# Attention with float32r scores: two heads in the array's row halves, two-bank units, and one generated order of all steps

**Profile.** The page is one execution under the profiler, slowest core; times in us unless marked ns, Lnnn a source line. Parts: engine busy times, 40 slices in busy tenths (PEclk is TensorE's granted clock), DMA queues, the critical chain, the costliest instruction groups (busy, mean ns, idle before and its releaser), DMA issues.

```text
span 443.8 us, 10067 instructions
## 1 busy us (share of the span) xinstructions
PE 402.4 (91%) x2512; PEld 172.8 (39%) x2512; DVE 314.5 (71%) x868; ACT 261.0 (59%) x539; POOL 153.0 (34%) x440
## 2 busy tenths in 40 slices
PE   0969799999998899999999999999999999989985
PEld 0546555445542333333333333333333333334331
DVE  6798786767657678778778787787787788434355
ACT  1244355532534787787787786786786786852220
POOL 7054253423111524514524524524523523400110
PEclk9999899999998999999999999999999999999998
DMA  8400000000003000000000000000000000001002
GB/s 280 157 0 2 0 1 0 3 1 1 1 0 95 2 0 2 3 1 1 0 0 0 0 0 0 0 0 0 0 0 0 0 0 0 2 1 71 24 0 96
DMA packets 5255, 8.28 MB, mean 19 GB/s; under 512 B 368, under 2 KB 1648, under 8 KB 5232
## 3 DMA queue, kind: packets, MB, share of 16 engines
q1 hardware_dynamic: 3888, 7.34, 4.7%
q10 hardware_dynamic: 1344, 0.66, 0.5%
HBM read 5.90 MB, written 2.10 MB: 18 GB/s over the span
## 4 chain that ended last, share of the span: by engine, by line
PE 76%; DVE 14%; issue 5%; ACT 2%; POOL 1%; DMA 1%; DVEq 0%; POOLq 0%
PE bank L960 17%; PE bank L945 16%; PE bank L895 15%; PE bank L821 7%; PE bank L991 6%; PE bank L845 6%; PE bank L916 4%; PE bank L866 3%; DVE xn L636 1%; DVE parts L711 1%; DVE w_qkv L670 1%; DVE xnT L768 1%; PE bank L980 1%; ACT probs L610 1%; PE bank L801 1%
## 5 line engine op out<-in xcount | busy, mean ns | idle before, releaser
L610 ACT ACTIVATE probs<-bank 128x512 f32<-128x512 f32 (+3 forms) x384 | 166.2, 493 | 76.9 <-PE bank L945 73.7
L895 PE MATMUL bank<-kst,qst 96*128 (+4 forms) x384 | 119.6, 330 | 7.3 <-DVE top L670 3.6
L945 PE MATMUL bank<-qst,kst 99*128 (+4 forms) x384 | 120.1, 334 | 1.8 <-ACT probs L610 0.7
L661 DVE TENSOR_REDUCE top<-bank 128x1 f32<-128x512 f32 x128 | 84.1, 686 | 22.2 <-PE bank L895 22.0
L960 PE MATMUL bank<-probs,v_grp 128*32 128x512 f32 (+3 forms) x768 | 82.4, 497 | 1.7 <-POOL probs L505 0.9
L670 DVE CUSTOM_DVE_ANT_0 w_qkv<-bank,causal,top 128x384 f32<-128x384 f32 (+3 forms) x120 | 63.7, 557 | 14.7 <-PE bank L895 12.1
L945 PEld LDWEIGHTS bank<-qst,kst 99*128 (+1 forms) x384 | 34.8, 97 | 91.4 <-issue 46.0
L505 POOL TENSOR_SCALAR_AFFINE_SELECT probs<-probs 128x512 f32<-128x512 f32 x64 | 41.0, 641 | 72.4 <-ACT probs L610 72.2
L670 DVE CUSTOM_DVE_ANT_0 w_qkv<-bank,causal 128x128 f32<-128x128 f32 (+3 forms) x112 | 51.4, 489 | 18.6 <-PE bank L895 11.7
L895 PEld LDWEIGHTS bank<-kst,qst 96*128 (+1 forms) x384 | 37.4, 98 | 51.2 <-issue 29.3
L460 POOL TENSOR_SCALAR top_parts<-top 128x4 bf16<-128x4 f32 x64 | 15.3, 239 | 118.8 <-DVE top L670 118.8
(11 more groups left out here) (72 smaller groups left out, 372.9 us busy)
## 6 DMA issues: line engine op xcount, KB each, us to landing
x_sb<-L_attn_x SPq DMA_DIRECT2D x8, 256.0 KB, 9.5
out<-x_sb SPq DMA_DIRECT2D x8, 256.0 KB, 2.0
w_qkv<-L_attn_Wq SPq DMA_DIRECT2D x1, 1024.0 KB, 8.1
probs<-L_ffn_weight SPq DMA_DIRECT2D x1, 1024.0 KB, 10.5
w_linT<-L_attn_Wo SPq DMA_DIRECT2D x1, 1024.0 KB, 5.3
w_qkv<-L_attn_Wk ACTq DMA_DIRECT2D x1, 256.0 KB, 4.0
w_qkv<-L_attn_Wv ACTq DMA_DIRECT2D x1, 256.0 KB, 6.1
cos_sb<-rope_cos ACTq DMA_DIRECT2D x1, 64.0 KB, 6.5
```

The costliest lines, as they stand in the source:

```text
L610: act.activation(probs[:, i % PROBS, j, 512 - w:512], bank[:, SCORE_BANKS[(i * HG + j) % 3], 0:w], ACT.Exp, scale=SM_SCALE).then_inc(exp_d ...
L661: dve.tensor_reduce(to, bank[:, b, :], AX.X, ALU.max).then_inc(max_taken, 1)
L895: pe.matmul(bank[:, b, 0:n * P], q_rows(KS, g, j, s), k_rows(KS, g, half * SPAN, n), start=True, stop=True).then_inc(max_scored, 1)
L945: pe.matmul(bank[:, SCORE_BANKS[i % 3], 0:w], k_rows(KM, g, kt), q_rows(KM, g, j, SPAN * (b + 1) - w // P, w // P), start=True, stop=True) ...
```

**Starting point.**

| | before |
|---|---|
| time, median of 3 runs | 446.4 us (445.5 to 446.7) |
| span of the profiled execution | 443.8 us, 2.6 us under the median time; it has no time of its own on record |
| mean granted TensorE clock in it | 0.985 |
| PE busy | 402.4 us (91%), 2512 matmuls |
| PEld busy | 172.8 us (39%) |
| DVE busy | 314.5 us (71%), 868 instructions |
| ACT busy | 261.0 us (59%), 539 instructions |
| POOL busy | 153.0 us (34%), 440 instructions |

**Task.**

```python
xn = layernorm(x)                          # x: (1, 1024, 512), float32
q = (xn @ Wq)                              # 32 heads of 16
k, v = xn @ Wk, xn @ Wv                    # 8 groups of 16, shared by 4 heads each
q, k = apply_rope(q, cos, sin), apply_rope(k, cos, sin)
scores = einsum('bhqd,bhkd->bhqk', q, k_h) / sqrt(16)
scores = where(causal, finfo.min, scores)
ctx = einsum('bhqk,bhkd->bhqd', softmax(scores), v_h)
s = ctx.reshape(b, t, 512) @ Wo
w_q = ternary_quantize_groupwise(weight)   # +scale, 0 or -scale by groups of 128
g = silu(xn @ w_q.T)
out = x + s * g
```

**Modification.**

- The score operands are float32r. A q or k value is its float32r rounding plus a float32r rest, and three products of them fill 48 partitions in place of 96. The maximum is split in two parts, which makes 50.
- Two heads of a group sit in partitions 0 to 49 and 64 to 113, so that their matmuls use the two row halves of the array. Their scores go to two neighbouring banks, a unit. There are three units for both passes. Where the scores of a head are at most 256 wide, the unit holds four heads. VectorE and ScalarE each read a whole unit in one instruction.
- The causal mask of the first pass is added by TensorE, with four small bfloat16 matmuls for each pair of heads on the diagonal; a VectorE reduction then takes the maximum, negated.
- q is turned once for each tile, in float32, and kept as `q_high` and `q_low`. The stack of each block of 512 queries and 4 heads is put together by six DMAs. The maxima go through DRAM: one store and two loads for each block.
- All blocks with the first 512 queries come first, then those with the last 512. A function `plan` sorts all steps of all engines into one order each, by readiness and rank with a cost for each step, and the kernel is written out along it, without a loop. Projections, the gating branch and half of the output projection stand between attention's steps.
- Normalisation, and the copy of each merged tile, are on ScalarE. GpSimd adds x in the first 8 of the 12 parts of the end.

```diff
--- before.py
+++ after.py
-NPROD = 6
-KS = NPROD * HD
-KM = KS + 3
+KD = 3 * HD
+KS = KD + 2
+ROW = P // 2
+PAIRS = HG // 2
...
+BLOCKS = [(g, b) for b in range(2) for g in range(NG)]
+NB = len(BLOCKS)
+Q_BUFS = 4
+PROBS = 4
...
+def pairs_of(width):
+
+    return (BOTH,) if 2 * width <= W else range(PAIRS)
...
+TURNS_FOR = {"PE": ("rows", "back", "q_turn", "k_turn", "value", "x_turn", "project", "max", "score", "w_turn", "linear",
+                    "out", "merge"),
+             "ACT": ("deviation", "normalise", "x_out", "v_out", "k_split", "q_out", "k_out", "rows", "drain", "w_out",
+                     "merge", "score", "gate"),
+             "DVE": ("rotate", "k_rest", "q_rest", "invert", "moments", "back", "gate", "join", "finish", "add", "scales", "max",
+                     "signs"),
+             "POOL": ("rope_sum", "split", "mask", "quantise", "add"),
+             "SP": ("fetch", "store", "load", "w_fetch", "x_again", "write")}
+
+
...
+def plan():
...
+def walk(engine, steps):
+    for kind, *args in ORDERS[engine]:
+        steps[kind](*args)
...
-        qst = sb("qst", [KM, NH * T], BF16)
-        kst = sb("kst", [KM, NG * T], BF16)
+        q_high = sb("q_high", [P, DC, T], F32R)
+        q_low = sb("q_low", [P, DC, T], F32R)
+        qst = sb("qst", [P, Q_BUFS, PAIRS, W], F32R)
+        kst = sb("kst", [P, NG, T], F32R)
+        k_parts = sb("k_parts", [P, NG, 2, ROW], F32R)
...
+        def pair_view(b, p, w):
+
+            if p != BOTH:
+                return bank[:, b:b + 2, 0:w].unsqueeze(1)
+            return bank[:, b:b + 2, 0:2 * w].rearrange("p r (q n) -> p q r n", q=PAIRS)
...
+            def load(n):
+                g, b = BLOCKS[n]
+                buf, tokens = n % Q_BUFS, slice(b * W, (b + 1) * W)
+                if n >= Q_BUFS:
+                    sp.wait_ge(scored, scores_through(n - Q_BUFS))
+                sp.wait_ge(low_done, SPAN * (b + 1))
+                for r in range(2):
+                    first = g % (NG // 2) * 2 * HD + r * HD
+                    for slot, part in enumerate((q_high, q_low, q_high)):
+                        to = r * ROW + slot * HD
+                        src = part[first:first + HD, g // (NG // 2):DC:DC // PAIRS, tokens]
+                        sp.dma_start(qst[to:to + HD, buf, :, :].bitcast(F32), src.bitcast(F32)).then_inc(q_in[buf], 16)
+
+            def store(n):
+                buf = n % Q_BUFS
+                sp.wait_ge(row_copied, n + 1)
+                sp.dma_start(m_home[n], m_rows[:, n % 2, :].bitcast(F32)).then_inc(row_stored, 16)
+                sp.wait_ge(row_stored, 16 * (n + 1))
+                rows = m_home[n].rearrange("(r i m) q -> r i (m q)", r=2, i=2)
+                for r in range(2):
+                    to = qst[r * ROW + KD:r * ROW + KS, buf, :, :].bitcast(F32)
+                    sp.dma_start(to.rearrange("p m q -> p (m q)"), rows[r]).then_inc(row_in[buf], 16)
+
...
+            def q_out(t):
+                act.wait_ge(q_turned, t + 1)
+                act.activation(q_high[:, :, t * P:(t + 1) * P], by_chunk(bank[:, MISC_BANK, :]),
+                               ACT.Copy).then_inc(high_done, 1)
...
+            def exponential(n, kt, p):
+                b, r, w = unit_banks("score", n, kt, p), ROUND[n, kt], queries(BLOCKS[n][1], kt)
+                act.wait_ge(scored, SCORE_AT["score", n, kt, p] + 1)
+                if r < PROBS:
+                    act.wait_ge(w_turned, DC)
+                wait(act, valued, r + 1 - PROBS)
+                to = probs[:, r % PROBS, :, W - w:W].rearrange("p (q r) n -> p q r n", q=PAIRS)[:, pair_slice(p)]
+                act.activation(to, pair_view(b, p, w), ACT.Exp, scale=SM_SCALE).then_inc(exp_done, 1)
...
+            def q_rest(t):
                 dve.wait_ge(high_done, t + 1)
-                if t >= 1:
-                    dve.wait_ge(low_done, t)
-                stk = parts[:, t % 2]
-                dve.tensor_tensor(heads(rest[:, :]), heads(roped[:, :]), stk[:, :, 0, :], ALU.subtract).then_inc(rest_done, 1)
-                dve.wait_ge(rest_done, t + 1)
-                q, k = heads(rest[:, 0:D]).unsqueeze(2), heads(rest[:, D:QK]).unsqueeze(2)
-                dve.tensor_copy(stk[:, 0:NH, 3:5, :], q.broadcast_to([P, NH, 2, HD]))
-                dve.tensor_copy(stk[:, NH:QKH, 1:5:3, :], k.broadcast_to([P, NG, 2, HD])).then_inc(mid_done, 1)
+                tile = slice(t * P, (t + 1) * P)
+                dve.tensor_tensor(q_low[:, :, tile], by_chunk(bank[:, MISC_BANK, :]), q_high[:, :, tile],
+                                  ALU.subtract).then_inc(low_done, 1)
...
+            def k_split(t):
                 act.wait_ge(roped_done, t + 1)
-                if t >= 2:
-                    act.wait_ge(stacked, QKH // 8 * (t - 1))
-                stk = parts[:, t % 2]
-                q, k = heads(roped[:, 0:D]).unsqueeze(2), heads(roped[:, D:QK]).unsqueeze(2)
-                act.activation(stk[:, 0:NH, 0:3, :], q.broadcast_to([P, NH, 3, HD]), ACT.Copy)
-                act.activation(stk[:, NH:QKH, 0:4:3, :], k.broadcast_to([P, NG, 2, HD]), ACT.Copy)
-                act.activation(stk[:, NH:QKH, 5:6, :], k, ACT.Copy).then_inc(high_done, 1)
+                wait(act, k_turned, t)
+                k = heads(roped[:, t % 2, D:QK]).unsqueeze(2)
+                for r in range(2):
+                    to = k_parts[:, :, r, 0:2 * HD].rearrange("p g (i d) -> p g i d", d=HD)
+                    last = act.activation(to, k.broadcast_to([P, NG, 2, HD]), ACT.Copy)
+                last.then_inc(k_high, 1)
...
+            def k_rest(t):
+                dve.wait_ge(k_high, t + 1)
+                parts = k_parts[:, :, :, :]
+                k = heads(roped[:, t % 2, D:QK]).unsqueeze(2).broadcast_to([P, NG, 2, HD])
+                dve.tensor_tensor(parts[:, :, :, 2 * HD:KD], k, parts[:, :, :, 0:HD], ALU.subtract).then_inc(k_low, 1)
...
-            def maximum(g, s, half, j, early=False):
-                n, c = tile_no(g, s), chunk_no(g, s, half, j)
-                dve.wait_ge(max_scored, c + 1)
-                if (half, j) == (0, 0):
-                    wait(dve, split_step, (n - 1) * 5)
-                i = (chunks_before(s) + half * HG + j) % 3
-                b = EARLY_BANK if early else MAX_BANKS[i]
-                tiles = s + 1 - half * SPAN
-                to = top[:, s % 2, half, j:j + 1]
-                if tiles > SPAN:
-                    dve.tensor_reduce(to, bank[:, b, :], AX.X, ALU.max).then_inc(max_taken, 1)
-                    return
-                start = LOWEST
-                if half:
-                    dve.wait_ge(max_taken, chunk_no(g, s, 0, j) + 1)
-                    start = top[:, s % 2, 0, j:j + 1]
-                pass_waits(dve, dve_passed)
-                w = tiles * P
-                to_see = seen_early[:, 0:w] if early else seen[:, i, 0:w]
-                dve.tensor_tensor_reduce(to_see, bank[:, b, 0:w], causal[:, SPAN * P - w:], 1.0, start,
-                                         ALU.add, ALU.max, to).then_inc(max_taken, 1)
...
+            def maximum(n, s, p, h):
+                b = unit_banks("max", n, s, p, h)
+                dve.wait_ge(max_scored, MAX_AT["max", n, s, p, h] + 1)
+                wait(dve, split_done, n - 1)
+                to = m_neg[:, n % 2, h, :, :].rearrange("p r (q s) -> p q r s", q=PAIRS)[:, pair_slice(p), :, s % SPAN]
+                dve.tensor_reduce(to, pair_view(b, p, keys(s, h)), AX.X, ALU.max, negate=True).then_inc(max_taken, 1)
...
+            def k_turn(t):
+                pe.wait_ge(k_low, t + 1)
+                unit_free("k_turn", t)
+                for g in range(NG):
+                    at = unit_banks("k_turn", t) * W + g * P
+                    both = k_parts[:, g, :, :].rearrange("p r n -> p (r n)")
+                    last = pe.matmul(banks_flat[:, at:at + P], both, ident_r[:, :], start=True, stop=True)
+                last.then_inc(k_turned, 1)
...
-            def score_for_max(g, s, half, j, early=False):
...
-                n = min(s + 1 - half * SPAN, SPAN)
-                pe.matmul(bank[:, b, 0:n * P], q_rows(KS, g, j, s), k_rows(KS, g, half * SPAN, n),
-                          start=True, stop=True).then_inc(max_scored, 1)
...
+            def score_for_max(n, s, p, h):
+                g, buf, b, w = BLOCKS[n][0], n % Q_BUFS, unit_banks("max", n, s, p, h), keys(s, h)
+                pe.wait_ge(q_in[buf], 96 * (n // Q_BUFS + 1))
+                pe.wait_ge(k_placed, SPAN * (h + 1))
+                unit_free("max", n, s, p, h)
+                diag = diagonal(s, h)
+                for i, q in enumerate(pairs_in(p)):
+                    for r in range(2):
+                        rows = row_half(r, KD)
+                        last = pe.matmul(bank[:, b + r, i * w:(i + 1) * w],
+                                         qst[rows, buf, q, s % SPAN * P:(s % SPAN + 1) * P],
```

(189 more changed lines are left out.)

889 lines of the change are left out of this document (415 added, 474 removed).

**Estimate beforehand.** TensorE was taken to bound the kernel: 198 us of float32 work, 63 of scores and 50 of turns, diagonal matmuls and layout changes make about 310, plus 30 for start, tail and waits: 340 us, range 315 to 385.

**Effect.** Run time went down by 12.3%.

The kernel after takes 391.2 us (median of 4 runs, 389.8 to 400.1), beside 446.0 us for the kernel before on the same chip: a ratio of 0.877, with a 95% interval of 0.874 to 0.881. That is 55 us less, and 51 us more than the 340 us forecast; the range ended at 385.

A forecast was written before the change was run, and what follows sets the result against it.

The forecast's parts named there:

- The direction and the mechanism: Whole kernel: TensorE bounds it, and two heads side by side halve the score stream; faster by over 0.3% with 0.93.
- came off the limit as forecast: VectorE and ScalarE: busy about 255 and 210 us after the change, where 315 and 261 were busy before.
- the sum for TensorE: TensorE's busy time after the change: float32 work, score stream and the remaining small work, about 310 us.
- 198 of float32 work: TensorE's values 82, projections 53, gating branch 32 and output projection 31 us, left as they are, together 198.
- 63 for the score pairs: Both score passes on TensorE: two heads side by side halve 127 us to 63, if float32r streams as fast as bfloat16.
- 50 for turns, the diagonal's matmuls and changes of layout: On TensorE: all turns, the diagonal's small matmuls and changes between array layouts, put at 50 us together.
- 127 were counted for their columns: Score passes before the change: 768 matmuls of 384 columns on average, 0.165 us each, 127 us.
- For start and waits 30 us: Time added to TensorE's 310 us: a start of some 13 us, a tail of about 10, and waits for units.
- whether float32r streams as fast as bfloat16: Score matmuls on TensorE: the condition on which the halved stream takes 63 us.
- The way to the slower side: Score stream: float32r several times slower per column, or row halves one after the other, loads exposed; 530 us; slower 0.06.
- a single factor of two: Score stream: only one of the two factors of two in that slower case; about 400 us, still faster.

**Why the prediction was wrong.**

**The direction and the mechanism were right.** TensorE was the limit before (76% of the chain of waits), and the narrower score stream made the kernel faster, 446.0 to 391.2 us. The main cause of the gain is that two heads' matmuls run in the two row halves of the array at once: their starts are 3 ns apart, and a pair of 512 columns among other pairs takes 242 ns, where one bfloat16 matmul of the same width took 220. From start to next start the score matmuls hold TensorE for 116.3 us in place of 174.5. The turns, without the bfloat16 stacks, save 17 us more, and the new mask matmuls give 22 back; that accounts for 53 of the 56 us between the two spans. With both heads put in one row half, and nothing else changed, the kernel took 529.1 us; in the stretches at full clock it was 54 us slower over three quarters of TensorE's work, so some 70 in all, more than the whole gain, and the rest was a lower granted clock. VectorE (248 us busy) and ScalarE (204) came off the limit as forecast.

**The step that failed is the sum for TensorE.** It was 310 us: 198 of float32 work, 63 for the score pairs, 50 for turns, the diagonal's matmuls and changes of layout. The trace has 355 us busy. Without idle time, the score pairs hold TensorE for 110 us, 47 more than the 63, since 63 was the time of their columns alone; the kernel before already showed more than that: its 768 score matmuls held TensorE for 174.5 us from start to next start, where 127 were counted for their columns. Masks and turns took 58 (19 and 38) where 50 had to pay for the changes as well. The float32 work took 187, as 198 added up busy times that overlap, and this hid 11 us of the miss. For start and waits 30 us were forecast and 33 came.

**What the terms left out is the price of changing the array's layout.** The forecast named the changes inside its 50, but turns and masks alone fill that term, and nobody had counted the changes. The new order puts scores (row halves), values (column groups) and float32 work (whole array) between each other step by step: 351 changes, against 206 before. Each takes 0.11 to 0.22 us by the trace, about 62 us in all against 25 (an estimate from steps of 512 columns). The function `plan` of the kernel after itself adds 0.1 us to its cost for each change, 35 us in all; this could have been read, and it is about half of the measured price. Before's trace didn't warn of it, because its scores used the whole array, like the projections, and passed into them without a gap (0.22 us from a score to the next float32 matmul). Reordering the same instructions so that only 266 changes remain, 86 and not 181 of them between whole array and row halves, took the kernel to 375.1 us: 16 us back, with 18 expected, and as its clock was higher, the order's own share is between 9 and 16. With 398 changes it took 415.3 us; 11 of the 24 us more were busy TensorE, 13 were waits from the poorer order.

Of the 47 us that the score pairs took too much, up to 29 are their own part of these changes (159 first pairs at 0.097 us and 159 last ones at 0.084), and some 6 the 242 ns in place of 220 for a pair of 512, in proportion for the others. The rest was not taken apart; narrow pairs are in it, which took 0.11 to 0.15 us for 128 columns among other pairs, where columns alone give 0.055. These are estimates from the trace.

**The second part is float32r's weight loads.** The forecast asked whether float32r streams as fast as bfloat16, and it nearly does (a pair among pairs takes 242 ns, and 218 in bfloat16, loads included). But a load of 128 columns takes 187 ns in float32r and 93 in bfloat16, and it shows where it is not hidden: the first pair after a change takes 339 ns with float32r and 226 with bfloat16, same order. The kernel before had float32 loads of 190 to 206 ns beside 97 for bfloat16, so the question could have been asked. All score tiles in bfloat16 gave 362.5 us, 29 less; 4 of these are the turns of k, and the DMAs carry half the bytes, which was not tried apart. The two parts share the load behind a change, and their gains don't add: together they gave 357.4 us, where TensorE's share of the chain had fallen to 62% and VectorE's had risen to 17%.

**The way to the slower side** was priced at 530 us for four times the stream, with 400 for a single factor of two, and did not happen: the halves do work together. Both heads in one row half took 529 us, but this is no confirmation of the 530. The factor of two alone was priced at 63 us, and is worth some 70 at full clock; it stands on 391 and not on 340, and the lower clock did the rest.

**What the mask matmuls cost** is some 17 us, by the stretches at full clock of a run without them. Its times, 379 to 391 us, came at a lower clock than the kernel after's and show it less well.

**What to carry to other kernels.**

Price tensor work that is split over row halves or column groups by its runs: count the changes between layouts in the order of steps, and take the price of one from the starts at such a place, not from the columns alone. A fine interleaving that hides the other engines can pay more in changes than it saves; here one rule that prefers to stay in the layout gave 9 to 16 of 391 us back. A narrower or cheaper stream makes the weight load the next thing to look at: read its duration for the type that is to be used. Where two runs differ in granted clock and have the same order of matmuls, compare them over the stretches in which both stood at full clock.

**What the runs showed of the hardware.**

- Leaving or entering row halves against whole-array float32 costs about 0.19 us, in two parts: a gap of about 0.09 us behind the last matmul of the old layout, and 0.10 us with the first of the new one. With bfloat16 weights, going into row halves leaves only the gap (first pair 226 ns against 218).
- Two matmuls of 512 columns took 242 ns in the two row halves and 477 ns in one, at full clock (float32r, among other pairs).
- Float32r's weight loads of 128 columns took 187 to 188 ns in the score passes, about as long as the float32 loads of projections, gating and output (189 to 197), and bfloat16's 93 to 94. The Trainium skill, page "TensorE: Matmul & The Clock Gate", section "LDWEIGHTS (loading the stationary operand)", has columns / 1.2, by estimate 107 ns for 128 columns, without naming a type; bfloat16 comes near it, float32r does not, and the measurement decides.
- With both heads in one row half the granted clock was 0.849 over the span, and 0.50 of full speed (1.2 GHz) for 112 us in which PE was busy for 111.81. In the kernel after it was 0.982. The cause stays open.
